# Moving the ternary quantisation of two weight matrices from GpSimd to VectorE in a two-layer decoder kernel

## The chip, the cores and the metric

The kernel runs on all 8 cores of one Trainium2 chip. Each core computes one batch element of 8; the weights are the same on every core. The metric is the device time in microseconds of the slowest core, as the median of several executions. TensorE does the matmuls, VectorE, ScalarE and GpSimd the elementwise work; each engine runs its own instructions in program order and waits for the others by semaphores.

## The reference, cut to what matters

The model is a two-layer decoder on x of shape (8, 128, 128), with a context of 120 rows per batch element:

```python
x = x + L0_attn(layernorm(x))                  # linear attention, 16 heads
x = x + L0_xattn(ctx, layernorm(x))            # cross-attention, 16 heads of 64, 120 context keys + 128 own keys
x = x + L0_ffn(layernorm(x))                   # 32 experts of width 64, the best 8 weighed, and a shared one
x = x + L1_attn(layernorm(x))                  # retention, 8 heads of 128, RoPE on 64 of them
x = x + L1_xattn(ctx, layernorm(x))            # cross-attention, 8 heads of 64
x = x + L1_ffn(layernorm(x))                   # ternary feed-forward

def ternary_linear(x, w):                      # in L1_ffn, for w_up (512, 128) and w_down (128, 512)
    alpha = mean(abs(w))
    w_t = sign(w) * (abs(w) > 0.5 * alpha)
    w_q = w + stop_gradient(w_t - w)           # the value is w_t, rounded through w
    x_norm = x / (rms(x) + 1e-8)
    return einsum('bsd,fd->bsf', x_norm, w_q)
```

So both weight matrices of the last stage have to be turned into {-1, 0, 1} on the chip, with a threshold that needs the mean over the whole matrix. They depend on the weights alone, not on x.

## The kernel before, in words

The program writes out one instruction stream per engine by hand. The order of the code is the order of execution on each engine, and semaphores tie the engines together. All weights are loaded by SyncE's queue at the start, in a fixed order. The stages follow each other since each needs the residual stream of the one before: linear attention, first cross-attention, experts, retention, second cross-attention, feed-forward. Between the stages TensorE runs matmuls on a tile of ones (`keep_warm`), which compute nothing that is used.

Cross-attention (`cross`, one function per engine) works in units of four heads: four units in the first (a = 0), two in the second (a = 1). For a unit TensorE computes a guard product (`guard`) whose row maxima VectorE takes (`maxima`, L885) and spreads on a diagonal (`diag`, L890); TensorE computes the scores (`scores`) and takes the maxima off (`take_off`, L501); ScalarE takes the exponentials (`exponentials`, L1179 and L1182) into `p_c` and `p_l`; TensorE weighs the values with them (`weigh`, L539) and sums the rows of the exponentials (`sums`, L519), for all units but the last from the sum `p_s` that GpSimd makes (`added`, L1329). ScalarE turns the row sums into their inverses by a logarithm and an exponential (`inverses`, L1190 and L1194). VectorE multiplies the weighed values by them (`normalise`, L901, its multiplications shown as L767), and TensorE projects the result (`project`, L548). In TensorE's order, `weigh(u - 1)` and `sums(u - 1)` follow `scores(u)` and `take_off(u)`; behind the loop stand the projections of all units but the last two, then `sums` and `weigh` of the last unit, then the two last projections. All row sums go to bank 7 of PSUM, so `sums` of a unit waits until the logarithm of the unit before has been read (`at_log`, L510).

ScalarE also makes two constant tiles for the experts, `ident_b` and `sel` (`repeater`, L1149 and L1150), behind the exponentials of unit 1 of the first cross-attention, and the sums of absolute values of the two ternary matrices (`absolutes`, L1158) behind those of unit 2. TensorE adds these sums up over the partitions behind the first cross-attention (L586). VectorE scales the total to the two thresholds `thr` and `thr_n` (L927, L928) in the normalisation that follows. GpSimd then makes the ternary weights in five steps per matrix (`ternary`, L1347): two comparisons, their difference, minus w, plus w. The first matrix (`up`) stands behind the keys of the second cross-attention, beside the experts; the second (`down`) stands behind the bias addition of the retention stage (L1366), beside the retention. TensorE waits for the second matrix ahead of the feed-forward (L725).

In the retention stage VectorE applies RoPE: for q and then k a product with the sines, a product with the cosines (L1008, shown as L767), both from PSUM, and an addition of the two products in SBUF (L1010, shown as L764). ScalarE applies SiLU to the parts that are not turned and then to the turned ones (L1264, L1265), and TensorE computes the scores from those.

## Time and profile before

| | |
|---|---|
| median of 3 executions | 112.53 us (112.41 to 112.81) |
| the profiled execution | 112.48 us |
| its span, slowest core (core 4) | 110.9 us |
| spans of the 8 cores | 108.9 to 110.9 us |
| busy: TensorE / VectorE / ScalarE / GpSimd | 95.7 / 54.9 / 51.0 / 34.0 us |

The profile records one execution on its slowest core, in microseconds from the first instruction. The time of an execution is longer than the span, since it holds what lies around the instructions too. A row of the timeline gives the start, the time it took, the engine (PE is TensorE, DVE VectorE, ACT ScalarE, POOL GpSimd), the line of the kernel, the operation, its output and inputs with their shapes, and in brackets the idle time of the engine before it with what ended that. Like instructions that follow each other are merged into a row with their count; the time then goes from the start of the first to the end of the last. The line of a helper function stands for all its callers: L329 is any single matmul, L764 an addition and L767 a multiplication on VectorE.

### The profile page before, as it was taken

How to read it: one execution, taken by the hardware profiler on the slowest of the kernel's cores; microseconds unless marked ns; L12 is line 12 of the kernel's file. 1: busy time of each engine (PE TensorE's matmuls, PEld its weight loads, DVE VectorE, ACT ScalarE, POOL GpSimd, SP SyncE). 2: the span in 40 equal slices, each digit the busy share in tenths (PEclk: the TensorE clock that was granted, in tenths of full speed). 3: DMA queues.
4: the chain of work that ended last, by engine and by line, in shares of the span. 5: the costliest groups of instructions: out<-in, count | busy, mean ns of one | idle time of the engine just before them, and what ended most of it. 6: DMA issues, size and time to landing. Idle time of an engine off the chain costs nothing.

```text
span 110.9 us, 2287 instructions; the slowest of 8 cores (108.9 to 110.9 us)
## 1 busy us (share of the span) xinstructions
PE 95.7 (86%) x725; PEld 71.3 (64%) x725; DVE 54.9 (49%) x169; ACT 51.0 (46%) x109; POOL 34.0 (31%) x38
## 2 busy tenths in 40 slices
PE   4962796399999989998999998995999998998990
PEld 1441772398768767865998974982954676574480
DVE  3483048206884711352678632695654397014332
ACT  1304095133448995167975100177930353554080
POOL 0211035200035060039998207983212100401000
PEclk9999579959999999999999999999999999999999
DMA  1899689999999710000000000000000000000000
GB/s 46 135 250 208 207 325 391 353 322 309 308 373 330 307 50 0 6 0 0 0 3 0 0 0 9 0 0 0 0 0 0 6 0 0 0 9 3 0 0 24
DMA packets 2878, 11.02 MB, mean 99 GB/s; under 512 B 442, under 2 KB 1458, under 8 KB 2226
## 3 DMA queue, kind: packets, MB, share of 16 engines
q1 hardware_dynamic: 2722, 10.79, 30.9%
q8 instruction: 6, 0.10, 0.3%
q10 hardware_dynamic: 144, 0.09, 0.3%
q14 instruction: 6, 0.05, 0.1%
HBM read 10.81 MB, written 0.07 MB: 98 GB/s over the span
## 4 chain that ended last, share of the span: by engine, by line
PE 56%; DVE 13%; issue 9%; ACT 7%; DMA 7%; SPq 2%; POOL 1%; POOLq 1%; DVEq 1%; ACTq 0%
PE psum L329 33%; DMA xat_sb<-xat 7%; PE psum L519 3%; PE psum L539 3%; PE psum L638 3%; DVE arena L764 2%; PE psum L548 2%; DVE nmax L885 2%; PE psum L501 2%; PE psum L487 2%; ACT ln_sum L1190 2%; PE psum L705 2%; DVE arena L767 1%; PE psum L349 1%; PE psum L490 1%
## 5 line engine op out<-in xcount | busy, mean ns | idle before, releaser
L329 PE MATMUL psum<-warm_b 128*128 128x512 bf16 (+1 forms) x70 | 18.6, 400 | 1.8 <-DVE warm_b L792 1.5
L329 PEld LDWEIGHTS psum<-warm_b 128*128 128x128 bf16 x70 | 7.0, 105 | 9.0 <-issue 4.6
L1329 POOL TENSOR_TENSOR p_s<-p_c,p_l 128x512 f32<-128x512 f32 x4 | 5.1, 1279 | 20.2 <-ACT p_l L1182 19.0
L1294 POOL TENSOR_TENSOR rstd<-ag,half_n 128x1 f32<-128x1 f32 x6 | 3.3, 552 | 21.6 <-DVE ag L777 17.4
L767 DVE TENSOR_TENSOR o_t<-psum,inverse 128x128 f32<-128x128 f32 x12 | 2.9, 286 | 12.8 <-ACT inverse L1194 12.8
L1103 ACT ACT_TABLE_LOAD x6 | 7.7, 1283 | 2.4 <-DVE v L806 2.3
L329 PE MATMUL psum<-hT,moe_sb 128*128 128x128 f32 (+1 forms) x68 | 8.4, 278 | 0.0
L329 PE MATMUL psum<-hT,xat_sb 128*128 128x128 f32 x48 | 7.5, 327 | 0.8 <-DVE hT L915 0.8
L329 PEld LDWEIGHTS psum<-hT,xat_sb 128*128 128x128 f32 x48 | 7.1, 239 | 1.4 <-issue 1.4
L329 PEld LDWEIGHTS psum<-hT,moe_sb 128*128 128x128 f32 (+1 forms) x68 | 7.8, 189 | 0.1
L885 DVE TENSOR_REDUCE nmax<-psum 128x4 f32<-128x992 f32 x6 | 7.1, 1186 | 0.5 <-PE psum L470 0.5
L1310 POOL TENSOR_TENSOR wv_lo<-xat_sb,wv_hi 128x512 fp32r<-128x512 f32 x3 | 3.8, 1271 | 10.7 <-ACT wv_hi L1129 10.7
L767 DVE TENSOR_TENSOR arena<-psum,rows_sb 128x512 f32<-128x512 f32 (+1 forms) x8 | 4.4, 554 | 3.5 <-PE psum L329 3.5
L1264 ACT ACTIVATE arena<-psum 64x512 f32<-64x512 f32 x2 | 1.2, 592 | 10.3 <-PE psum L329 10.2
L329 PEld LDWEIGHTS psum<-hT,ret_sb 128*128 128x128 f32 x48 | 5.4, 192 | 0.6 <-issue 0.6
L329 PE MATMUL psum<-hT,ret_sb 128*128 128x128 f32 x48 | 5.6, 276 | 0.1
L329 PE MATMUL psum<-c0T,xat_sb 128*128 128x120 f32 x16 | 3.6, 398 | 2.4 <-DMA xat_sb<-xat 2.4
L487 PE MATMUL psum<-aq,ak 64*120 64x128 f32 x48 | 5.2, 289 | 0.4 <-DVE nmax L885 0.4
L949 DVE SCALAR_TENSOR_TENSOR arena<-psum,con_sb,arena 128x128 f32<-128x128 f32 x16 | 4.7, 341 | 1.5 <-ACT arena L1243 1.5
L539 PE MATMUL psum<-p_c,v_c 120*64 120x128 f32 x48 | 5.0, 281 | 0.3 <-DVE o_t L767 0.3
L875 DVE CAST ak_r<-psum 128x512 fp32r<-128x512 f32 (+1 forms) x4 | 2.2, 558 | 6.0 <-PE psum L329 5.9
L487 PEld LDWEIGHTS psum<-aq,ak 64*120 64x120 f32 x48 | 3.6, 179 | 2.3 <-issue 2.3
(227 smaller groups left out, 212.3 us busy)
## 6 DMA issues: line engine op xcount, KB each, us to landing
xat_sb<-xat SPq DMA_DIRECT2D x4, 512.0 KB, 9.7
ret_sb<-ret SPq DMA_DIRECT2D x1, 2048.0 KB, 26.0
xat_sb<-xat SPq DMA_DIRECT2D x1, 1280.0 KB, 13.2
down_sb<-down SPq DMA_DIRECT2D x1, 1152.0 KB, 20.8
moe_sb<-moe SPq DMA_DIRECT2D x1, 1104.0 KB, 15.2
moe_sb<-moe SPq DMA_DIRECT2D x1, 1024.0 KB, 17.5
rows_sb<-rows SPq DMA_DIRECT2D x1, 632.0 KB, 11.7
ffn_sb<-ffn SPq DMA_DIRECT2D x1, 512.0 KB, 12.0
```

The costliest lines, as they stand in the source:

```text
L329: return mm(out, w, m, start=True, stop=True)
L487: mm(bank(b + h, rows=slice(0, S2))[:, i * S:(i + 1) * S], ak[half, p, 0:S2], aq[half, p, :], start=(i == 0), stop=False, skip_group_check ...
L519: last = mm(bank(7, 2 * S)[half, :], ones_f[0:rows_, 0:HD], p[0:rows_, 2 * h * S:2 * (h + 1) * S], start=(i == 0), stop=(i == len(parts) - 1),
L539: last = mm(weighed_in(a, u, i)[half, :], v[a][:, 4 * u + 2 * i + h, :], p[u % 2][0:rows_, at:at + S], start=((i == 0 or u == units - 1) a ...
L638: mm(bank(7, D), hw[:, j, i * S:(i + 1) * S], part(down, DOWN, "wd", (4 * j + i) * D, D), start=False, stop=False, skip_group_check=True)
L767: return V.tensor_tensor(out, a, b, ALU.mult)
L885: V.tensor_reduce(out, src, AX_X, ALU.max, negate=True).then_inc(s["at_max"], 1)
L949: V.scalar_tensor_tensor(out=out, in0=up, scalar=b, in1=g, op0=ALU.add, op1=ALU.mult)\
L1103: A(warm[:, at:at + 1], ones_f[0:1, 0:1], func)
L1294: P.tensor_tensor(rstd[:, 0:1], ag[:, 1:2], half_n[:], ALU.pow).then_inc(s["ln_rstd"], 1)
L1310: P.tensor_tensor(wv_lo[:, at], part(tile, table, "v", i * BANK, BANK), wv_hi[:, at].bitcast(F32), ALU.subtract).then_inc(s["wv_lo"], 1)
L1329: P.tensor_tensor(p_s[:], p_c[u % 2][:], p_l[u % 2][:], ALU.add).then_inc(s["at_added"], 1)
```

## The change

The ternary weights are made on VectorE, in three instructions per matrix: (w > t) - w, then (w < -t) minus that, then w minus that. The first matrix is made between the normalisations of units 1 and 2 of the first cross-attention. The first step of the second matrix stands between those of units 2 and 3, its other two steps behind the last product of the experts. GpSimd has no ternary work any more.

For this the absolute sums move on ScalarE from behind unit 2's exponentials to behind unit 0's, and `ident_b` and `sel` from behind unit 1 to behind the last inverse. TensorE's product that totals the sums moves from behind the cross-attention into `weigh(1)`, into two free columns of bank 6, and VectorE's thresholds move into `normalise(1)`. The first matrix has a scratch tile `t_gt` of its own.

The row sums of the last unit of each cross-attention go to bank 1 instead of bank 7, and do not wait for the logarithm of the unit before. Only semaphores are left out of the diff (`te_sum`, `te_gt`, `te_lt` go, `te_above`, `te_below` come).

```diff
...
@@ -226,7 +226,7 @@
         wabs, thr, thr_n = sb("wabs", [128, 2]), sb("thr", [128, 2]), sb("thr_n", [128, 2])
-        t_gt, t_lt = sb("t_gt", [128, DFF]), sb("t_lt", [128, DFF])
+        t_gt, t_lt = [sb(f"t_gt{i}", [128, DFF]) for i in range(2)], sb("t_lt", [128, DFF])
         t_abs = t_lt
         f_g, f_sq = (cut(i).rearrange("p (c t) -> p c t", c=CHUNKS) for i in range(2))
         share = sb("share", [128, 1])
@@ -279,6 +279,9 @@
         def added_no(a, u):
             return a * (UNITS[0] - 1) + u
+        def sums_in(a, u):
+            return bank(1 if u == UNITS[a] - 1 else 7, 2 * S)
         def weighed_in(a, u, i):
@@ -506,7 +509,7 @@
                     n = unit_no(a, u)
-                    if n:
+                    if 0 < u < units - 1:
                         pe.wait_ge(s["at_log"], n)
                     if u < units - 1:
                         pe.wait_ge(s["at_added"], added_no(a, u) + 1)
@@ -516,7 +519,7 @@
                         parts = ((p_c[u % 2], S2), (p_l[u % 2], S))
                     for i, (p, rows_) in enumerate(parts):
                         for h, half in enumerate(halves):
-                            last = mm(bank(7, 2 * S)[half, :], ones_f[0:rows_, 0:HD],
+                            last = mm(sums_in(a, u)[half, :], ones_f[0:rows_, 0:HD],
                                       p[0:rows_, 2 * h * S:2 * (h + 1) * S], start=(i == 0), stop=(i == len(parts) - 1),
                                       skip_group_check=True)
                     last.then_inc(s["at_sums"], 1)
@@ -532,6 +535,9 @@
                             pe.wait_ge(s["cx_v1_out"], 1)
                     if n:
                         pe.wait_ge(s["at_normed"], pair_no(a, 2 * u))
+                    if n == 1:
+                        pe.wait_ge(s["te_abs"], 2)
+                        one(bank(6, 2 * S + 2)[:, 2 * S:], ones_f[:], wabs[:])
                     for i in range(2):
                         for p, v, rows_ in ((p_c, v_c, S2), (p_l, v_l, S)):
                             for h, half in enumerate(halves):
@@ -582,8 +588,6 @@
-            pe.wait_ge(s["te_abs"], 2)
-            one(bank(1, 2), ones_f[:], wabs[:]).then_inc(s["te_sum"], 1)
             pe.wait_ge(s["xat1_in"], 16)
             for b, name in ((3, "k"), (4, "ks")):
                 for p in range(PAIRS[1]):
@@ -864,6 +868,23 @@
                 V.tensor_scalar(mrow[at:at + 1, :], mrow8[at:at + 1, :], -MASKED, MASKED, ALU.mult, ALU.add)
             V.tensor_scalar(mcol[:], mask8[:], -MASKED, MASKED, ALU.mult, ALU.add).then_inc(s["mask_ok"], 1)
+            def ternary(i, name, steps):
+                w = part(ffn, FFN, name)
+                for step in steps:
+                    if step == 0:
+                        dve.wait_ge(s["te_thr"], 1)
+                        V.scalar_tensor_tensor(out=t_gt[i][:], in0=w, scalar=thr[:, i:i + 1], in1=w, op0=ALU.is_gt,
+                                               op1=ALU.subtract).then_inc(s["te_above"], 1)
+                    if step == 1:
+                        dve.wait_ge(s["te_above"], i + 1)
+                        V.scalar_tensor_tensor(out=t_lt[:], in0=w, scalar=thr_n[:, i:i + 1], in1=t_gt[i][:], op0=ALU.is_lt,
+                                               op1=ALU.subtract).then_inc(s["te_below"], 1)
+                    if step == 2:
+                        dve.wait_ge(s["te_below"], i + 1)
+                        V.tensor_tensor(w, w, t_lt[:], ALU.subtract).then_inc(s["te_all" if i else "te_up"], 1)
             def cross(a, stage):
                 units = UNITS[a]
@@ -894,6 +915,11 @@
                 def normalise(u):
                     n = unit_no(a, u)
+                    if n == 1:
+                        dve.wait_ge(s["at_weighed"], pair_no(a, 2 * u + 1) + 1)
+                        total = bank(6, 2 * S + 2)[:, 2 * S:]
+                        V.tensor_scalar(thr[:], total, 0.5 / (D * DFF), None, ALU.mult)
+                        V.tensor_scalar(thr_n[:], total, -0.5 / (D * DFF), None, ALU.mult).then_inc(s["te_thr"], 1)
                     dve.wait_ge(s["at_inverse"], n + 1)
                     for i in range(2):
                         if i == 0 or u == units - 1:
@@ -906,8 +932,12 @@
                     maxima(u)
                     if u >= 2:
                         normalise(u - 2)
-                for u in range(units - 2, units):
-                    normalise(u)
+                if a == 0:
+                    ternary(0, "up", range(3))
+                normalise(units - 2)
+                if a == 0:
+                    ternary(1, "down", (0,))
+                normalise(units - 1)
             dve.wait_ge(s["la_out"], 1)
@@ -923,9 +953,6 @@
                                    op1=ALU.mult).then_inc(s["v_link"], 1)
             links[0] += 1
-            dve.wait_ge(s["te_sum"], 1)
-            V.tensor_scalar(thr[:], bank(1, 2), 0.5 / (D * DFF), None, ALU.mult)
-            V.tensor_scalar(thr_n[:], bank(1, 2), -0.5 / (D * DFF), None, ALU.mult).then_inc(s["te_thr"], 1)
             dve.wait_ge(s["v_link"], links[0])
             dve.wait_ge(s["ln_rstd"], OUTNORM + 1)
             dve.wait_ge(s["bias_ok"], 2)
@@ -996,6 +1023,8 @@
             hidden(QUADS, (0,))
             weighted(2)
             weighted(3)
+            dve.wait_ge(s["te_up"], 1)
+            ternary(1, "down", (1, 2))
             dve.wait_ge(s["mo_out"], 1)
@@ -1187,7 +1216,7 @@
                     act.wait_ge(s["at_sums"], n + 1)
                     if n:
                         act.wait_ge(s["at_inverse"], n)
-                    A(ln_sum[:], bank(7, 2 * S), ACT.Ln).then_inc(s["at_log"], 1)
+                    A(ln_sum[:], sums_in(a, u), ACT.Ln).then_inc(s["at_log"], 1)
                     if n:
                         act.wait_ge(s["at_normed"], pair_no(a, 2 * u))
                     act.wait_ge(s["at_log"], n + 1)
@@ -1207,11 +1236,11 @@
                     exponentials(u)
                     if u:
                         inverses(u - 1)
-                    if a == 0 and u == 1:
-                        repeater()
-                    if a == 0 and u == 2:
+                    if a == 0 and u == 0:
                         absolutes()
                 inverses(units - 1)
+                if a == 0:
+                    repeater()
                 if a == 1:
                     load_table(ACT.Gelu)
@@ -1344,27 +1373,9 @@
             pool.wait_ge(s["cx_k1_cos"], 1)
             pool.wait_ge(s["cx_k1_sin"], 1)
             P.tensor_tensor(ak[:, 0:PAIRS[1], 0:S2], kx[2][:], kx[3][:], ALU.add).then_inc(s["cx_k1_ok"], 1)
-            def ternary(i, name):
-                w, gt, lt = part(ffn, FFN, name), t_gt[:], t_lt[:]
-                pool.wait_ge(s["te_thr"], 1)
-                if i:
-                    pool.wait_ge(s["te_up"], 1)
-                P.tensor_scalar(gt, w, thr[:, i:i + 1], None, ALU.is_gt).then_inc(s["te_gt"], 1)
-                P.tensor_scalar(lt, w, thr_n[:, i:i + 1], None, ALU.is_lt).then_inc(s["te_lt"], 1)
-                pool.wait_ge(s["te_gt"], i + 1)
-                pool.wait_ge(s["te_lt"], i + 1)
-                P.tensor_tensor(gt, gt, lt, ALU.subtract).then_inc(s["p_link"], 1)
-                pool.wait_ge(s["p_link"], 2 * i + 1)
-                P.tensor_tensor(gt, gt, w, ALU.subtract).then_inc(s["p_link"], 1)
-                pool.wait_ge(s["p_link"], 2 * i + 2)
-                P.tensor_tensor(w, w, gt, ALU.add).then_inc(s["te_all" if i else "te_up"], 1)
-            ternary(0, "up")
             root(RETENTION)
             pool.wait_ge(s["ln_norm"], RETENTION)
             biased(3, "gnb")
-            ternary(1, "down")
             low_v(xat1, XAT1, 3)
             root(XATT1)
             low_h(2)
```

## Rows read from the trace of the kernel before

**Rows 1.** The page's chain that ended last: share of the span by engine

```profile
PE 56%; DVE 13%; issue 9%; ACT 7%; DMA 7%; SPq 2%; POOL 1%; POOLq 1%; DVEq 1%; ACTq 0%
```

**Rows 2.** Timeline of VectorE in the retention stage

```profile
70.80 0.69 DVE L767 TENSOR_TENSOR arena<-psum,rows_sb 128x512 f32<-128x512 f32 x1 [0.20 <-PE psum L329]
...
71.59 1.74 DVE L764 TENSOR_TENSOR arena<-arena 128x512 f32<-128x512 f32 x1
...
74.63 1.79 DVE L764 TENSOR_TENSOR arena<-arena 128x512 f32<-128x512 f32 x1
```

**Rows 3.** Timeline of GpSimd in the same stretch

```profile
71.51 1.27 POOL L1357 TENSOR_TENSOR t_gt<-t_gt,t_lt 128x512 f32<-128x512 f32 x1
...
74.60 1.27 POOL L1361 TENSOR_TENSOR ffn_sb<-ffn_sb,t_gt 128x512 f32<-128x512 f32 x1
```

**Rows 4.** Timeline of ScalarE in the same stretch

```profile
71.68 0.59 ACT L1264 ACTIVATE arena<-psum 64x512 f32<-64x512 f32 x1 [10.24 <-PE psum L329]
...
76.51 0.63 ACT L1264 ACTIVATE arena<-arena 64x512 f32<-64x512 f32 x1 [0.58 <-DVE arena L764]
```

**Rows 5.** Timeline of TensorE in the same stretch

```profile
68.67 5.59 PE L329 MATMUL psum<-hT,ret_sb 128*128 128x128 f32 x48
...
77.29 2.23 PE L329 MATMUL psum<-arena 128*128 128x128 f32 x16 [1.31 <-ACT arena L1264]
```

**Rows 6.** ScalarE in the first cross-attention: two rows of the timeline, and line L1158

```profile
34.78 0.38 ACT L1190 ACTIVATE ln_sum<-psum 128x256 f32<-128x256 f32 x1 [0.29 <-PE psum L519]
...
38.63 0.37 ACT L1190 ACTIVATE ln_sum<-psum 128x256 f32<-128x256 f32 x1
...
L1158 ACT ACTIVATE t_lt<-ffn_sb x2: 615/622/629, 39.4 to 40.2; 128x512 f32<-128x512 f32 x2
```

**Rows 7.** Timeline of VectorE in the first cross-attention

```profile
39.68 0.49 DVE L767 TENSOR_TENSOR o_t<-psum,inverse 128x128 f32<-128x128 f32 x2 [1.45 <-ACT inverse L1194]
...
43.06 0.49 DVE L767 TENSOR_TENSOR o_t<-psum,inverse 128x128 f32<-128x128 f32 x2 [2.89 <-ACT inverse L1194]
...
45.17 0.49 DVE L767 TENSOR_TENSOR o_t<-psum,inverse 128x128 f32<-128x128 f32 x2 [1.63 <-ACT inverse L1194]
```

**Rows 8.** Timeline of TensorE in the first cross-attention

```profile
34.08 0.60 PE L519 MATMUL psum<-p_s,ones_f 128*64 128x256 f32 x4
...
37.63 0.60 PE L519 MATMUL psum<-p_s,ones_f 128*64 128x256 f32 x4
...
40.31 0.44 PE L539 MATMUL psum<-p_c,v_c 120*64 120x128 f32 x4 [0.34 <-DVE o_t L767]
...
46.13 0.28 PE L329 MATMUL psum<-wabs,ones_f 128*128 128x2 f32 x2
...
46.27 2.02 PE L329 MATMUL psum<-c1T,xat_sb 128*128 128x120 f32 x16
```

**Rows 9.** Timeline of TensorE in the second cross-attention

```profile
97.21 0.65 PE L519 MATMUL psum<-p_c,ones_f 120*64 120x256 f32 x4 [0.38 <-ACT ln_sum L1190]
...
98.27 0.44 PE L539 MATMUL psum<-p_c,v_c 120*64 120x128 f32 x4
...
100.24 0.68 PE L548 MATMUL psum<-xat_sb,o_t 128*128 128x128 f32 x4 [0.23 <-DVE o_t L767]
```

**Rows 10.** VectorE's groups by line and shape: busy us, mean ns of one | idle before

```profile
L922 DVE SCALAR_TENSOR_TENSOR xn<-psum,ag,rows_sb 128x128 f32<-128x128 f32 x1 | 0.3, 350 | 0.1
...
L932 DVE SCALAR_TENSOR_TENSOR res<-xn,rstd,resb 128x128 f32<-128x128 f32 x1 | 0.4, 351 | 0.3 <-POOL rstd L1294 0.3
...
L767 DVE TENSOR_TENSOR diag<-con_sb,nmax 128x512 fp32r<-128x512 f32 x6 | 4.2, 692 | 0.6
...
L767 DVE TENSOR_TENSOR o_t<-psum,inverse 128x128 f32<-128x128 f32 x12 | 2.9, 286 | 12.8 <-ACT inverse L1194 12.8
```

**Rows 11.** Timeline of VectorE behind the experts

```profile
65.91 0.30 DVE L772 BATCH_NORM_STATS2 st<-psum 128x6 f32<-128x128 f32 x1 [1.86 <-PE psum L667]
```

**Rows 12.** Timeline of VectorE in the second cross-attention

```profile
97.64 0.49 DVE L767 TENSOR_TENSOR o_t<-psum,inverse 128x128 f32<-128x128 f32 x2 [3.85 <-ACT inverse L1194]
```

More of the change, by code:

```diff
@@ L119 @@
     "re_out", "gn_var", "gn_ln", "gn_rstd",
-    "te_abs", "te_sum", "te_thr", "te_gt", "te_lt", "te_up", "te_all", "ff_root", "ff_up", "ff_g", "ff_sq", "ff_ms", "ff_rms", "ff_dn",
+    "te_abs", "te_thr", "te_above", "te_below", "te_up", "te_all", "ff_root", "ff_up", "ff_g", "ff_sq", "ff_ms", "ff_rms", "ff_dn",
     "y_ok",
```

## The prediction

> **What bounds the kernel now.** The chain that ended last comes first: 56% of it is TensorE and 13% VectorE [rows 1]. TensorE is fed by hand in a fixed order and padded with warming matmuls, so a step gains only where TensorE or the engine that feeds it next waits for that step. GpSimd is 1% of the chain, so its ternary steps gain nothing by merely being removed; they matter if they hold somebody up. So I read stage by stage, engine beside engine, and three places stand out.
>
> In the retention stage, VectorE's two RoPE additions of two SBUF tensors, 128x512, take 1.74 and 1.79 us [rows 2], where a product with a PSUM operand of that size takes 0.69. Beside them GpSimd runs additions of the second ternary matrix [rows 3]. The first ends at 71.51+1.27=72.78 and the VectorE addition 0.55 later; the last ends at 75.87 and the VectorE addition 0.55 later, at 76.42. The equal 0.55 says that VectorE stood still until GpSimd was done. ScalarE's SiLU at 76.51 starts 0.09 behind the second addition [rows 4], and TensorE, idle 1.31 us, starts the scores 0.78 behind that [rows 5]. This is the step that ends the stage.
>
> In the first cross-attention, ScalarE makes `ident_b` and `sel` ahead of unit 2's exponential, so the logarithm of unit 1 starts only at 38.63, with no idle time ahead of it [rows 6], its normalisation at 39.68 [rows 7], and TensorE's weighing of unit 2 at 40.31 after 0.34 idle [rows 8]. In the second cross-attention the last row sums wait for the bank's reader: 0.38 idle behind the logarithm before 97.21 [rows 9].
>
> **First cross-attention.** `sel` and `ident_b` go behind unit 3, so unit 2's exponential runs some 0.7 us earlier and no longer holds the logarithm of unit 1. That then follows its row sums, which start at 37.63 [rows 8]. Sums lead to their logarithm in 0.70 (unit 0: 34.08 to 34.78, released by TensorE [rows 6, 8]). TensorE has one product more ahead of them, the total of the absolute sums, 0.14 from its start to the next matmul's (46.13 to 46.27). So 37.63+0.14+0.70=38.47 instead of 38.63: gain 0.16, and normalisation at 39.52, weighing at 40.15. Without that wait TensorE would be free at 40.31-0.34+0.14=40.11, so no more can be had here. The units behind it are a chain of the same lengths and shift by 0.16. At the end the old product, 0.14, leaves TensorE's way too, and TensorE runs without a gap from there to the next transposition. Sum here: **0.30**.
>
> This needs cover for what is added. ScalarE: the absolute sums, 2x0.62 and readouts, 1.43 in all [rows 6], start at 32.1 between the exponentials of units 0 and 1; unit 1's moves from 33.31 to 33.53, still ahead of the logarithm at 34.78, which waits for TensorE. The weights were issued at 10.0 and landed 12 us later, so the wait for them is long met. TensorE's wait for the sums (ready at 33.5) stands ahead of the weighing at 36.7. `sel` and `ident_b` take 2.1 from 44.9; the next ScalarE copy starts at 47.5 and shifts to 47.2. VectorE: the thresholds, two of 0.15, run in the idle 1.45 ahead of 39.68 [rows 7]; their old place was idle too.
>
> The ternary steps are the unknown: no two-tensor operation with a scalar of 128x512 is in the trace. At 128x128 it takes 0.351, a product 0.286, and the product takes 0.692 at 128x512 [rows 10]; so 0.692+0.065=**0.75** is taken, the low bound being the product's 0.69. With 0.10 from a step to one that needs it (70.80+0.69 to 71.59), the first matrix takes 0.75+0.10+0.75+0.10+0.69=2.39, from 40.0 to 42.4. The normalisation of unit 2, formerly at 43.06 after 2.89 idle [rows 7], is wanted at 42.8: covered. GpSimd must not hold these steps as it held RoPE: its `resb` addition, 40.17 to 40.64 behind the last `p_s`, in GpSimd's timeline, moves with unit 2's exponential to end by 39.9, just ahead. The second matrix's first step, 0.75, fills 1.63 idle ahead of 45.17. If the first cover fails, weighing and projection of unit 3 are late next.
>
> **Experts.** Nothing of the removed GpSimd work (the first matrix at 54.4 to 61.7) stands on a path: VectorE's products there read PSUM, at 0.34 and 0.69 as elsewhere. Two VectorE steps come in ahead of the wait for the experts' sum: 0.75+0.10+0.69, with 0.10 in front 1.64, into 1.86 idle [rows 11]. Cost nothing, 0.2 in hand. What queues behind them is the statistics, then the whole next stage. The added wait for the first matrix is met 20 us before. FEED needs the second matrix only at 104.
>
> **Retention.** GpSimd is free, so the additions are taken at 0.69. TensorE delivers q and k in 48 matmuls, six groups in 68.67 to 74.1 [rows 5], 0.905 each, and a reader starts 0.3 behind a group (71.68 for the third [rows 4]). The first addition ends at 72.28. ScalarE does its four q SiLUs by 74.2 and the k group from 74.40: two of 0.62 to 75.64. VectorE multiplies k at 72.61 and 73.51 and adds from 74.3 to 75.0. So the next bound is ScalarE behind TensorE's last k group: the waiting SiLU starts at 75.64 instead of 76.51. Gain **0.87**, not the 1.4 by which the addition is earlier. Bounds: nothing (if the additions stay slow) to 0.9 (TensorE's delivery).
>
> **Second cross-attention.** The last sums go to bank 1 and start at 96.65, when TensorE is free, not 97.21. The logarithm, 1.52 behind, comes at 98.2 instead of 98.7 and the normalisation at 99.2 instead of 99.80. But the weighing must wait for the first unit's normalisation, 97.64 to 98.13 [rows 12], and so still starts at 98.27 [rows 9]. Weighing takes 1.03 and the first projection 0.55, so the last projection can start at 99.85 instead of 100.24. Gain **0.39**; bounds 0.1 and 0.6. In the first cross-attention the last sums were held by TensorE's order, so the bank gives nothing there.
>
> **Sum.** 0.30+0.87+0.39=1.56. The profiled execution took 112.48, a span of 110.9 and 1.58 around it; that gives 110.92, and on the median of 112.53, 110.97: **111.0 us**.
>
> **Rivals.** (1) *Two-tensor steps with a scalar run at half rate on f32 SBUF inputs.* 384 columns cost 0.692-0.286=0.41, so 512 more cost 0.55 and a step 1.30. The first matrix ends at 43.5, unit 2's normalisation is 0.44 late, the second matrix's step ends at 45.2 and the first gain shrinks to nothing; the two steps behind the experts take 2.19 into 1.86, a loss of 0.31 after rounding. 112.53-1.56+0.30+0.31=111.6. Against it: with two SBUF tensors the operation takes 0.351, with one in PSUM 0.350 [rows 10]; half rate would add 0.14. Chance 0.09. The Trainium skill, "Vector Engine (DVE) Microarchitecture Reference", section 7 "Points that are easy to get wrong", states that this instruction halves its throughput with two SBUF sources that are not bf16; by that rule the time is this rival's, and the trace's equal pair speaks against it.
>
> (2) *The retention stage keeps its length*, because the additions wait for something else than GpSimd or ScalarE ends the stage anyway. Only 0.30 and 0.39 are left: 112.53-0.69=111.8. The equal 0.55 speaks against it, the tight ScalarE order for it. Chance 0.12.
>
> (3) *Slower:* 1.76 us is simply what VectorE needs for two SBUF tensors of 128x512, GpSimd or not. Then a step takes 1.82, the first matrix 5.6, to 45.6; unit 3's normalisation starts at 47.95 instead of 45.17, a loss of 2.78-0.14; the two steps at the experts lose 3.8-1.9=1.9; retention gains nothing and the second cross-attention its 0.39. 112.5+2.64+1.9-0.39=116.7. It turns into a loss from about 1.25 us a step. Against it: `diag`, two SBUF inputs, 0.692 [rows 10]. Chance 0.03.
>
> **Numbers.** The forecast, within 0.4 of 111.0, has 0.72, the rivals 0.09, 0.12 and 0.03, and 0.04 is left for more gain than I see. The range reaches up over rivals 1 and 2 to 111.9, and down by the upper bounds of the gains (0.03 and 0.21) and 0.25 for the spread of the runs (112.41 to 112.81) to 110.5. About 0.3% (0.34 us) is what a measurement of this kernel can tell from no change: faster 0.94, the same 0.03 (a quarter of rival 2, where the first cover fails with it), slower 0.03.
>
> **What would show it.** RoPE additions of 0.69; the SiLU of the turned k 0.65 to 1 us closer to the retention matmuls; ternary steps of 0.75; the statistics behind the experts still released by TensorE; normalisations of units 2 and 3 still released by ScalarE; the second cross-attention's last sums with no wait. Wrong if a ternary step stands directly ahead of a late normalisation or of those statistics.

## The result and the profile after

The changed kernel takes **110.88 us** (median of 3 executions, 110.78 to 110.91) against 112.53; the ratio estimated from these executions is 0.9845, with a 95% interval of 0.9801 to 0.9888. 111.0 was predicted. The profiled execution took 110.78, its slowest core is core 6 with a span of 109.2. Some executions, with a lower TensorE clock on part of the cores, take 114 to 121 us; no time given here is of these, and the trace of e1, which comes from one of 114.83, is read on core 4, which kept its clock.

The same program on two cores differs by up to 4 us at the start, where it waits for its weights, so spans don't compare stages. Lengths between fixed instructions of one trace do: from the first weighing matmul on, each stage has the same length on all cores within 0.04 us. The stages below are measured so. The brackets give when an instruction starts, before and after; a row without a start begins where the row above ends.

| from | to | before | after | |
|---|---|---|---|---|
| first weighing, first cross-attention (33.15; 33.01) | its statistics (46.40; 46.22) | 13.25 | 13.21 | -0.04 |
| | statistics behind the experts (65.91; 65.50) | 19.51 | 19.28 | -0.23 |
| | first retention matmul (68.67; 68.24) | 2.76 | 2.74 | -0.02 |
| | group sums behind the retention (81.48; 80.13) | 12.81 | 11.89 | -0.92 |
| | first weighing, second cross-attention (94.88; 93.56) | 13.40 | 13.43 | +0.03 |
| | its statistics (101.03; 99.40) | 6.15 | 5.84 | -0.31 |
| | the output tile (108.66; 106.95) | 7.63 | 7.55 | -0.08 |
| sum | | 75.51 | 73.94 | -1.57 |

The page of after, busy time and the chain by engine:

```profile
PE 96.5 (88%) x725; PEld 71.8 (66%) x725; DVE 56.8 (52%) x175; ACT 51.3 (47%) x109; POOL 19.8 (18%) x28
...
PE 68%; DVE 9%; DMA 7%; issue 6%; ACT 4%; SPq 2%; POOLq 1%; POOL 1%; DVEq 0%; ACTq 0%
```

GpSimd lost 14.2 us of busy time. VectorE gained 1.9: the six ternary steps take 4.37, the RoPE additions 2.15 less, and the rest is overlap, since a row can start some 0.1 before the one ahead of it ends and busy time counts that once. VectorE's share of the chain fell from 13 to 9% [rows 1], TensorE's rose to 68%.

**Retention.** Timelines of VectorE, ScalarE and TensorE after (core 6, as all of after below):

```profile
71.16 0.69 DVE L768 TENSOR_TENSOR arena<-arena 128x512 f32<-128x512 f32 x1
...
73.84 0.69 DVE L768 TENSOR_TENSOR arena<-arena 128x512 f32<-128x512 f32 x1
```
```profile
73.93 0.59 ACT L1293 ACTIVATE arena<-psum 64x512 f32<-64x512 f32 x1 [0.30 <-PE psum L332]
...
75.16 0.63 ACT L1293 ACTIVATE arena<-arena 64x512 f32<-64x512 f32 x1
```
```profile
68.24 5.60 PE L332 MATMUL psum<-hT,ret_sb 128*128 128x128 f32 x48
...
75.94 2.23 PE L332 MATMUL psum<-arena 128*128 128x128 f32 x16 [0.39 <-ACT arena L1293]
```

Both RoPE additions take 0.69 instead of 1.74 and 1.79 [rows 2]. The second is done at 74.53, and yet the SiLU that reads it starts at 75.16, with no idle time in its row: ScalarE, which got the part of k that isn't turned only at 73.93, from TensorE, is the bound now. From the first retention matmul to the scores it is 75.94-68.24=7.70; before, 77.29-68.67=8.62 [rows 5].

**First cross-attention and experts.** Timelines of VectorE and TensorE after, then one row of TensorE before:

```profile
39.90 0.76 DVE L878 SCALAR_TENSOR_TENSOR t_gt<-ffn_sb,thr 128x512 f32<-128x512 f32 x1
40.76 0.75 DVE L882 SCALAR_TENSOR_TENSOR t_lt<-ffn_sb,thr_n,t_gt 128x512 f32<-128x512 f32 x1
41.62 0.69 DVE L886 TENSOR_TENSOR ffn_sb<-ffn_sb,t_lt 128x512 f32<-128x512 f32 x1
42.88 0.49 DVE L771 TENSOR_TENSOR o_t<-psum,inverse 128x128 f32<-128x128 f32 x2 [0.57 <-ACT inverse L1223]
43.28 0.74 DVE L878 SCALAR_TENSOR_TENSOR t_gt<-ffn_sb,thr 128x512 f32<-128x512 f32 x1
44.99 0.49 DVE L771 TENSOR_TENSOR o_t<-psum,inverse 128x128 f32<-128x128 f32 x2 [0.97 <-ACT inverse L1223]
...
63.56 0.74 DVE L882 SCALAR_TENSOR_TENSOR t_lt<-ffn_sb,thr_n,t_gt 128x512 f32<-128x512 f32 x1
64.41 0.69 DVE L886 TENSOR_TENSOR ffn_sb<-ffn_sb,t_lt 128x512 f32<-128x512 f32 x1
65.50 0.30 DVE L776 BATCH_NORM_STATS2 st<-psum 128x6 f32<-128x128 f32 x1 [0.40 <-PE psum L671]
```
```profile
36.47 0.34 PE L332 MATMUL psum<-wabs,ones_f 128*128 128x2 f32 x2
36.74 0.44 PE L545 MATMUL psum<-p_c,v_c 120*64 120x128 f32 x4
...
37.67 0.60 PE L522 MATMUL psum<-p_s,ones_f 128*64 128x256 f32 x4
...
40.13 0.44 PE L545 MATMUL psum<-p_c,v_c 120*64 120x128 f32 x4
...
45.95 1.94 PE L332 MATMUL psum<-c1T,xat_sb 128*128 128x120 f32 x16
47.73 1.02 PE L332 MATMUL psum<-xat_sb,c1T 128*120 128x512 f32 x2
```
```profile
48.13 0.59 PE L329 MATMUL psum<-xat_sb,c1T 128*120 128x512 f32 x1
```

A ternary step with a comparison takes 0.74 to 0.76, the last step of a matrix, a plain subtraction, 0.69. Behind the steps stand normalisations that still wait for ScalarE (0.57 and 0.97 left of 2.89 and 1.63 [rows 7]) and statistics that still wait for TensorE (0.40 left of 1.86 [rows 11]). All added VectorE work is covered.

**Second cross-attention.** Timelines of TensorE, VectorE, GpSimd and ScalarE after:

```profile
95.57 0.65 PE L522 MATMUL psum<-p_c,ones_f 120*64 120x256 f32 x4
...
97.07 0.44 PE L545 MATMUL psum<-p_c,v_c 120*64 120x128 f32 x4 [0.41 <-DVE o_t L771]
...
98.10 1.19 PE L554 MATMUL psum<-xat_sb,o_t 128*128 128x128 f32 x8
```
```profile
90.44 1.18 DVE L906 TENSOR_REDUCE nmax<-psum 128x4 f32<-128x992 f32 x1
92.08 0.69 DVE L771 TENSOR_TENSOR diag<-con_sb,nmax 128x512 fp32r<-128x512 f32 x1 [0.46 <-DVE nmax L906]
```
```profile
93.14 1.28 POOL L1358 TENSOR_TENSOR p_s<-p_c,p_l 128x512 f32<-128x512 f32 x1 [6.32 <-ACT p_l L1211]
```
```profile
92.00 0.59 ACT L1211 ACTIVATE p_l<-psum 128x512 f32<-128x512 f32 x1
...
97.11 0.38 ACT L1219 ACTIVATE ln_sum<-psum 128x256 f32<-128x256 f32 x1 [0.85 <-PE psum L522]
```

The last row sums wait for nothing (0.38 before [rows 9]); the weighing behind them now waits 0.41 for the first unit's normalisation, and the two projections run as one. Two starts are odd: `diag` follows `nmax`, on its own engine, after 0.46 (before, 0.11), and GpSimd's `p_s` starts 0.55 behind the end of `p_l` at 92.59 (before, 0.21). They become the subject of the last four experiments.

### The profile page after: what moved, and what is told of

It reads as the page before. It is cut to its first block, busy times and chain, and to the rows that moved or that the text cites. A ratio compares the mean times of both kernels' runs of the same rounds, so it can differ in the third digit from the quotient of the medians.

```text
span 109.2 us, 2276 instructions; the slowest of 8 cores (105.4 to 109.2 us)
## 1 busy us (share of the span) xinstructions
PE 96.5 (88%) x725; PEld 71.8 (66%) x725; DVE 56.8 (52%) x175; ACT 51.3 (47%) x109; POOL 19.8 (18%) x28
## 4 chain that ended last, share of the span: by engine, by line
PE 68%; DVE 9%; DMA 7%; issue 6%; ACT 4%; SPq 2%; POOLq 1%; POOL 1%; DVEq 0%; ACTq 0%
PE psum L332 38%; DMA xat_sb<-xat 7%; PE psum L545 5%; PE psum L504 3%; PE psum L490 3%; PE psum L642 3%; PE psum L522 3%; PE psum L554 3%; DVE nmax L906 2%; PE psum L493 2%; PE psum L709 2%; PE psum L352 1%; PE psum L358 1%; SPq L300 1%; ACT L1132 1%
## 5 line engine op out<-in xcount | busy, mean ns | idle before, releaser
L332 PE MATMUL psum<-warm_b 128*128 128x512 bf16 (+1 forms) x70 | 18.8, 402 | 1.7 <-DVE warm_b L796 1.5
L332 PEld LDWEIGHTS psum<-warm_b 128*128 128x128 bf16 x70 | 7.0, 105 | 8.9 <-issue 4.5
L332 PE MATMUL psum<-hT,moe_sb 128*128 128x128 f32 (+1 forms) x68 | 8.4, 278 | 0.0
L332 PE MATMUL psum<-hT,xat_sb 128*128 128x128 f32 x48 | 7.5, 327 | 0.8 <-DVE hT L945 0.8
L332 PEld LDWEIGHTS psum<-hT,xat_sb 128*128 128x128 f32 x48 | 7.1, 239 | 1.4 <-issue 1.4
L332 PEld LDWEIGHTS psum<-hT,moe_sb 128*128 128x128 f32 (+1 forms) x68 | 7.8, 189 | 0.1
L332 PEld LDWEIGHTS psum<-hT,ret_sb 128*128 128x128 f32 x48 | 5.4, 192 | 0.6 <-issue 0.6
L332 PE MATMUL psum<-hT,ret_sb 128*128 128x128 f32 x48 | 5.6, 277 | 0.1
L332 PE MATMUL psum<-c0T,xat_sb 128*128 128x120 f32 x16 | 3.9, 425 | 1.5 <-DMA xat_sb<-xat 1.5
```

What stands on the lines that cost most here:

```text
L332: return mm(out, w, m, start=True, stop=True)
```

## The experiments

**Is GpSimd the whole of the retention gain?** e7 is the kernel before without these steps; it leaves the second matrix as loaded, so its output is not the model's.

```diff
@@ gpsimd
-            ternary(1, "down")
@@ tensor
-            pe.wait_ge(s["te_all"], 1)
+            pe.wait_ge(s["te_up"], 1)
```

> The kernel before, without the ternary steps of the second matrix on GpSimd (left out altogether: the feed-forward uses w_down as loaded). If they cost 0.92 us by holding the RoPE additions: additions of 0.69, and the retention stage 11.55 instead of 12.47, all else as before. If the stage got shorter for another part of the change: 12.47.

Measured: both additions 0.69; first retention matmul to group sums 11.89, to the first warming matmul 11.55 (before 12.47), both as in the changed kernel; every other stage as before; first weighing to output 74.58 instead of 75.51. So the five GpSimd steps beside the retention cost 0.93 there and nothing elsewhere. The time, 112.24 us in one execution, doesn't show this gain by itself: its slowest core began the first weighing only at 33.83, before at 33.15.

**By what do they cost it?** e1 puts the same five steps back into the changed kernel, on a tile that nobody reads any more; three others put only one kind of step there.

```diff
             biased(3, "gnb")
+            pool.wait_ge(s["te_thr"], 1)
+            P.tensor_scalar(t_gt[0][:], p_s[:], thr[:, 1:2], None, ALU.is_gt)...
+            P.tensor_scalar(t_lt[:], p_s[:], thr_n[:, 1:2], None, ALU.is_lt)...
+            P.tensor_tensor(t_gt[0][:], t_gt[0][:], t_lt[:], ALU.subtract)...
+            P.tensor_tensor(t_gt[0][:], t_gt[0][:], p_s[:], ALU.subtract)...
+            P.tensor_tensor(p_s[:], p_s[:], t_gt[0][:], ALU.add)...
             low_v(xat1, XAT1, 3)
```

> The changed kernel, with the five GpSimd steps of the second matrix put back beside the retention stage, on scratch tiles (VectorE still makes the weights). If GpSimd's two-input additions hold VectorE's additions of two SBUF tensors: the two RoPE additions go from 0.69 back to about 1.75 us each, ending 0.55 behind a GpSimd addition, the waiting SiLU starts about 0.9 later, and the time is 111.8. If the additions became fast for another reason, they stay at 0.69 and the time at 110.9.

Timelines of VectorE, GpSimd and ScalarE in e1 (core 4):

```profile
73.14 0.69 DVE L768 TENSOR_TENSOR arena<-arena 128x512 f32<-128x512 f32 x1
```
```profile
73.46 1.50 POOL L1387 TENSOR_TENSOR p_s<-p_s,t_gt 128x512 f32<-128x512 f32 x1 [0.49 <-POOL t_gt L1385]
```
```profile
71.93 0.63 ACT L1293 ACTIVATE arena<-arena 64x512 f32<-64x512 f32 x1 [0.55 <-DVE arena L768]
...
73.23 0.59 ACT L1293 ACTIVATE arena<-psum 64x512 f32<-64x512 f32 x1
```

Measured: the first RoPE addition 1.75, the second 0.69; first retention matmul to group sums 12.27, to the first warming matmul 11.93; 110.6 us, one time. The stage is 0.38 longer, less than half of what was expected, and the trace says why: the last GpSimd addition began at 73.46, after 0.49 idle instead of 0.14, and found VectorE's running (73.14 to 73.83); this time GpSimd's took 1.50. Before, GpSimd's had begun at 74.60 and VectorE's at 74.63 [rows 2, 3]. In these rows whoever begins first goes through, and the other stands. The 0.38 is the first addition's alone: the SiLU of the turned q waits 0.55 for it, and ScalarE comes to k that much later, with no idle time. The other 0.54 of the 0.92 hung on the second addition, and so on GpSimd's lead of 0.03.

```diff
+            for i in range(6):
+                P.tensor_tensor((t_gt[0], t_lt)[i % 2][:], p_s[:], p_s[:], ALU.add)...
```

> The changed kernel with six GpSimd additions of 128x512, one behind the other without gaps, on scratch beside the retention stage. If a GpSimd addition that has begun holds VectorE's additions of two SBUF tensors: both RoPE additions take more than 0.69, up to 0.69+1.27, and end some 0.55 behind the end of a GpSimd addition; the retention stage (first of its 48 matmuls to the first warming matmul behind it) is 11.9 to 12.5 us instead of 11.55. If they are independent: 0.69 each and 11.55.

Timelines of VectorE and of GpSimd in e1b (core 4):

```profile
70.73 1.22 DVE L768 TENSOR_TENSOR arena<-arena 128x512 f32<-128x512 f32 x1
...
73.41 0.99 DVE L768 TENSOR_TENSOR arena<-arena 128x512 f32<-128x512 f32 x1
```
```profile
70.36 1.04 POOL L1383 TENSOR_TENSOR t_lt<-p_s 128x512 f32<-128x512 f32 x1
71.36 1.49 POOL L1383 TENSOR_TENSOR t_gt<-p_s 128x512 f32<-128x512 f32 x1
72.82 1.04 POOL L1383 TENSOR_TENSOR t_lt<-p_s 128x512 f32<-128x512 f32 x1
```

Each VectorE addition ends 0.54 to 0.55 behind the GpSimd addition in whose course it began (71.40 to 71.95, 73.86 to 74.40), as before. But the stage keeps its 11.89: the additions take 0.53 and 0.30 longer, and ScalarE isn't ready for their results any earlier. This is the direct sign that ScalarE, not VectorE, ends the stage now.

```diff
+            for i in range(5):
+                P.tensor_scalar((t_gt[0], t_lt)[i % 2][:], p_s[:], thr[:, 1:2], None, ALU.is_gt)...
```

> The same place, but GpSimd runs five comparisons with one SBUF tensor and a per-partition threshold (1.57 us each) and no addition. If only GpSimd's instructions with two tensor inputs hold VectorE: RoPE additions 0.69, stage 11.55. If any GpSimd instruction that reads SBUF does: additions above 0.69, stage 11.9 to 12.5.

Timelines of VectorE and of GpSimd in e2b (core 4):

```profile
68.79 0.97 DVE L768 TENSOR_TENSOR arena<-arena 128x512 f32<-128x512 f32 x1
...
71.47 0.69 DVE L768 TENSOR_TENSOR arena<-arena 128x512 f32<-128x512 f32 x1
```
```profile
68.53 1.56 POOL L1383 TENSOR_SCALAR t_gt<-p_s,thr 128x512 f32<-128x512 f32 x1
...
71.61 1.98 POOL L1383 TENSOR_SCALAR t_gt<-p_s,thr 128x512 f32<-128x512 f32 x1
```

A comparison, with one SBUF tensor, also holds VectorE, but the addition takes only 0.28 longer and ends (69.76) ahead of the comparison (70.09). The second addition began first, and the comparison took 0.42 longer. The stage keeps its length, 11.90.

```diff
+            for i in range(16):
+                P.memset((t_gt[0], t_lt)[i % 2][:], 1.0)...
```

> The same place, but GpSimd only writes: sixteen memsets of 128x512. If GpSimd's reading is what holds VectorE: RoPE additions 0.69, stage 11.55. If any GpSimd work on SBUF does: additions above 0.69 where they overlap memsets, stage 11.7 to 12.5.

Measured: both additions 0.69 under memsets of 0.53 that run on without a gap; stage 11.90. So what holds VectorE's additions is GpSimd's reading: instructions that only write leave them at 0.69. The Trainium skill, "SBUF — State Buffer", section "Who interferes with whom", states that a VectorE instruction with two SBUF inputs contends with a GpSimd instruction that reads SBUF and not with one that only writes, and that the order of issue decides who blocks. The additions (in e1 1.75 and 0.69, by who began first), the comparisons (0.97 and 0.69) and the memsets (0.69) agree with that. How long the first holds the other differs in the rows: GpSimd's additions to their end, the comparison for 0.28.

**The bank.** e4 undoes it in the changed kernel.

```diff
         def sums_in(a, u):
-            return bank(1 if u == UNITS[a] - 1 else 7, 2 * S)
+            return bank(7, 2 * S)
...
-                    if 0 < u < units - 1:
+                    if n:
                         pe.wait_ge(s["at_log"], n)
```

> The changed kernel with the last row sums back in bank 7 and waiting for the logarithm before. If the bank is worth what the prediction's term says: TensorE idles ahead of the last sums of the second cross-attention again and the time is 0.3 to 0.4 more, 111.2 to 111.3. If the wait for the first unit's normalisation ends the stage anyway: 110.9.

Timeline of TensorE in e4 (core 6):

```profile
94.10 0.65 PE L522 MATMUL psum<-p_c,ones_f 120*64 120x256 f32 x4 [0.40 <-ACT ln_sum L1219]
```

The wait is back, and the second cross-attention, from first weighing to statistics, takes 6.26 instead of 5.84; the first cross-attention keeps its 13.20. The bank is worth 0.42, more than the 0.31 by which the change shortened this stage, so something else in the change lengthened it. The time is 111.82 us (111.60 to 111.93), 0.9917 of the kernel before (0.9866 to 0.9968); that is 0.94 above the changed kernel, but 0.77 of it lies ahead of the first weighing of the slowest core (33.78 instead of 33.01).

**ScalarE's order.** e5 puts `ident_b` and `sel` back behind unit 1.

```diff
                     if u:
                         inverses(u - 1)
+                    if a == 0 and u == 1:
+                        repeater()
...
-                if a == 0:
-                    repeater()
```

> The changed kernel with the copies ident_b and sel back behind unit 1's exponentials. By the prediction's term the weighing of unit 2 moves 0.16 later; and GpSimd's p_s and resb additions move 0.7 later, into the first ternary steps, so one of these waits too. If the first matrix then misses its cover, the weighing of unit 3 is late as well: from the first weighing of the first cross-attention to the retention's first matmul 35.4 to 36.0 us instead of 35.23. If ScalarE's order does not matter: 35.23.

Measured: first cross-attention 13.25 instead of 13.20, first weighing to output 73.98 instead of 73.93; one time of 110.27 us, within the spread of the start. The order is worth 0.05, not the 0.16 of the forecast. GpSimd's `resb` addition fell beside a ternary step here and took 0.97 instead of 0.46; the step kept its 0.74.

**How much cover was left behind the experts?** e8 adds a third step there, on scratch.

```diff
+            V.scalar_tensor_tensor(out=t_gt[0][:], in0=part(ffn, FFN, "up"), scalar=thr[:, 0:1],
+                                   in1=part(ffn, FFN, "up"), op0=ALU.is_gt, op1=ALU.subtract)
             ternary(1, "down", (1, 2))
```

> The changed kernel with one more comparison step of 0.75 us on VectorE ahead of the two behind the experts, its result on scratch. If the two steps lie in idle time of which 0.40 is left: the statistics start 0.35 to 0.5 later, no longer released by TensorE, and from the first weighing to the retention's first matmul it is 35.6 to 35.7 us instead of 35.23. If more cover is there than the trace shows: 35.23.

Timeline of VectorE in e8 (core 6):

```profile
64.08 0.69 DVE L886 TENSOR_TENSOR ffn_sb<-ffn_sb,t_lt 128x512 f32<-128x512 f32 x1
64.69 0.29 DVE L776 BATCH_NORM_STATS2 st<-psum 128x6 f32<-128x128 f32 x1
```

The statistics follow the last step with no wait, and the stage up to them is 0.17 longer (19.46 instead of 19.29), less than the 0.35 to 0.5 expected. A step adds 0.67 to VectorE here (62.56 to 63.23), so 0.50 of cover had been left; 74.09 from first weighing to output, 111.15 us.

**The odd starts.** In e1, e1b, e2b and e3b, `p_s` of the second cross-attention starts 0.2 behind `p_l`, with more GpSimd instructions ahead of it, and the second cross-attention takes 5.71 instead of 5.84. In e8, one instruction more on VectorE was enough for `diag` to follow `nmax` at 0.11. So the four last runs only add tiny instructions that nobody uses: four memsets at VectorE's start (e9), six on GpSimd behind the retention's bias addition (e10), three one-element copies on ScalarE behind the group normalisation (e11), all of them (e12).

```diff
+            V.memset(rms[:, 0:1], 0.0)
...
+            for i in range(6):
+                P.memset(t_gt[0][0:1, i:i + 1], 1.0)
...
+            for i in range(3):
+                A(t_gt[0][0:1, 500 + i:501 + i], ones_f[0:1, 0:1], ACT.Copy)
```

> The changed kernel with four tiny memsets more at the start of VectorE, where it has time. In the changed kernel the diagonal of the second unit of the second cross-attention starts 0.46 behind its maxima on all cores, in the kernel before 0.11. If this pause belongs to a place in VectorE's list of instructions: it moves to an instruction a few earlier in the program, and the diagonal follows at 0.11. If it belongs to the data or the other engines: it stays at 0.46.

> The changed kernel with six one-element memsets more on GpSimd behind the bias addition of the retention stage, in idle time; nothing uses them. Theory: the 0.34 us by which GpSimd's addition of the two exponentials in the second cross-attention starts late belongs to a place in GpSimd's list of instructions; with six instructions more ahead of it, it starts 1.14 instead of 1.48 us behind the start of the second exponential's tile is written (0.21 instead of 0.55 behind its end), as in the kernel before, and the second cross-attention from first weighing to statistics takes 5.71 instead of 5.84. Rival: the ternary work that left GpSimd does it in another way (its long steps kept something warm); then the addition stays 0.55 behind and the stage at 5.84. First weighing to y 73.80 or 73.92.

> The changed kernel with three one-element copies more on ScalarE in the idle time behind the group normalisation's exponential; nothing uses them. Theory: the 0.3 us by which the last logarithm of the second cross-attention starts late (1.54 us behind the start of its row sums, 1.22 to 1.25 elsewhere) belongs to a place in ScalarE's list; it then starts 1.22 behind. The stage gains nothing or 0.05 by that, since the weighing ends with the inverse. Rival: the logarithm waits for something of this stage (the sums themselves, or the earlier exponential); then it stays at 1.54. Stage 5.79 to 5.84 either way.

> The changed kernel with both of these and four tiny memsets more at VectorE's start. Theory: the three delays move away together; second cross-attention from first weighing to statistics 5.65 to 5.71 instead of 5.84, group sums to first weighing 13.37 instead of 13.43, first weighing of the first cross-attention to y 73.7 to 73.8 instead of 73.92, time 110.7 to 110.8 against 110.9, 0.983 of the kernel before. Rival: the delays go to other places of the lists and cost there as much as they gave: 73.9, 110.9.

Timelines of VectorE in e9 (core 0), of GpSimd in e10 and of ScalarE in e11 (both core 6):

```profile
89.13 1.18 DVE L910 TENSOR_REDUCE nmax<-psum 128x4 f32<-128x992 f32 x1
90.42 0.69 DVE L771 TENSOR_TENSOR diag<-con_sb,nmax 128x512 fp32r<-128x512 f32 x1
```
```profile
91.87 1.28 POOL L1358 TENSOR_TENSOR p_s<-p_c,p_l 128x512 f32<-128x512 f32 x1 [5.97 <-ACT p_l L1211]
```
```profile
95.65 0.42 ACT L1223 ACTIVATE inverse<-ln_sum 128x256 f32<-128x256 f32 x1 [0.39 <-ACT ln_sum L1219]
96.32 0.38 ACT L1219 ACTIVATE ln_sum<-psum 128x256 f32<-128x256 f32 x1 [0.26 <-PE psum L522]
```

All three delays moved.

- e9: `diag` follows `nmax` at 0.11; the second cross-attention begins 0.03 to 0.05 earlier, but takes 5.87 instead of 5.84, and the output comes at 73.93 as without it; 111.27 us.
- e10: `p_s` starts 0.20 behind `p_l` (by the starts 0.79 instead of 1.14; the two larger figures of the expectation were wrong), the second cross-attention takes 5.71 and the output comes at 73.81 instead of 73.93; 110.66 us, one time.
- e11: the last logarithm starts 1.24 behind its sums instead of 1.54, but the pause of 0.3 went one instruction up, ahead of the first unit's inverse, for which everything waits: second cross-attention 6.10, output at 74.21, 111.19 us. That is outside what either theory said.
- e12: VectorE's and GpSimd's gains and ScalarE's loss together, 5.98, output at 74.03, 111.24 and 111.49 us: no gain. The theory of e12 was wrong since it took a pause for something that goes away. It goes elsewhere.

So each pause belongs to a place in its engine's list. In e11 the three copies push ScalarE's list by three entries; the last logarithm and the inverse ahead of it are three entries apart (each has two waits in front), so the pause kept its number in the list.

What pauses? All weights have landed by then, and still the DMA engines move something. Windows of 1 us, after (core 6) and e10 (core 6): busy time of TensorE, its weight loads, VectorE, ScalarE and GpSimd with the number of instructions, the granted clock, and in the last two columns DMA share and GB/s:

```profile
91.00:92.00 1.00, 0.63 (x6) 0.26 (x6) 0.63 (x1) 0.49 (x1) 0.00 (x0) 1.00 0.00 0
92.00:93.00 1.00, 1.00 (x17) 0.84 (x15) 0.69 (x1) 0.59 (x2) 0.00 (x0) 1.00 0.03 8
93.00:94.00 1.00, 1.00 (x10) 0.64 (x12) 0.00 (x0) 0.28 (x1) 0.86 (x1) 1.00 0.03 8
```
```profile
78.00:79.00 1.00, 1.00 (x11) 0.96 (x10) 0.00 (x0) 0.80 (x2) 0.71 (x1) 1.00 0.02 8
...
92.00:93.00 1.00, 1.00 (x9) 0.63 (x10) 0.00 (x0) 0.20 (x1) 1.00 (x1) 1.00 0.02 8
93.00:94.00 1.00, 1.00 (x18) 0.71 (x14) 0.00 (x0) 0.89 (x2) 0.16 (x1) 1.00 0.00 0
```

8 GB/s over 1 us is 8 KB. After, such a transfer comes shortly behind each pause (times by windows of 0.2 us): at 92.6 behind VectorE's (to 92.08), at 93.6 behind GpSimd's (to 93.14) and at 98.0 behind ScalarE's (to 97.11). In e10, VectorE's pause stays, and so does its transfer (92.0, pause to 91.16); GpSimd's moved from behind `p_s` to 78.4, beside `wv_lo` (from 77.44), three instructions ahead of `p_s`, where it delays nothing. ScalarE's came at 96.2 in e11 (pause to 95.65). In e1 one of 8 KB comes at 74.0, behind the 0.49 idle of GpSimd that ended at 73.46 and decided that run. The page lists two queues of kind "instruction" with six packets each, 0.10 and 0.05 MB, so packets of 8 KB are the second queue's. So the pause is most likely the engine stepping from one block of its instructions to the next, the transfer the block fetched behind it; no run shows this more directly. The Trainium skill, "Runtime: NRT & Kernel Launch", section "Instruction fetch mechanics", describes such a refill in blocks of 16 KiB and calls the cost of a crossing mostly hidden; here the transfers behind the pauses are of 8 KB, and three crossings show as pauses of 0.3 to 0.35 us.

## Why the prediction came out

**Retention, 0.87: measured 0.92**, alone in e7 0.93 by the whole length. The reading of the equal 0.55 held: e1, e1b and e3b show GpSimd's reads as the cause. The next bound was named rightly, ScalarE behind TensorE's last k group (e1b).

**Ternary step, 0.75: measured 0.74 to 0.76.** Rival 1 falls with it. The rule of the Trainium skill that stands beside that rival ("Vector Engine (DVE) Microarchitecture Reference", section 7 "Points that are easy to get wrong"), half throughput of this instruction with two SBUF sources that are not bf16, is not borne out by these steps, whose tensors are both f32 in SBUF: a plain subtraction of the same size takes 0.69. Rival 3 falls by the RoPE additions of 0.69, rival 2 by e7.

**First cross-attention, 0.30: measured 0.29 to the first retention matmul, but made up otherwise.** ScalarE's order was to give 0.16 and gave 0.05 (e5; 0.04 in the table). Two sizes failed. The first is the price of the product that totals the absolute sums, taken as 0.14, its distance to the next matmul's start. Ahead of unit 1's weighing that distance is 0.27 (36.47 to 36.74), and counted from the first weighing, the sums of unit 1 start at 37.67-33.01=4.66 instead of 37.63-33.15=4.48 [rows 8], 0.18 later. The second and larger one is the lead of these sums to their logarithm: it was read from unit 0 as 0.70 and is 0.76 for unit 1 (38.43), where ScalarE is idle just as then; why it is longer no run shows. So the logarithm was 0.06 earlier, not 0.16. What was lost came back at the stage's end by the same price: from the product's former place to L332's `xat_sb,c1T` it was 48.13-46.13=2.00 and is 47.73-45.95=1.78, a gain of 0.22 instead of 0.14. The other 0.08 lies in the matmul behind the product, the first of the 16 with `c1T`, which took 0.35 there and takes 0.27 now.

**Experts, nothing: right**, but 0.50 were in hand, not 0.2 (e8): the steps follow each other closer than their durations.

**Second cross-attention, 0.39: measured 0.31.** The mechanism was right, the size missed something that was in no view of the kernel before. The four combinations: bank 7 without GpSimd's pause 6.15 (before), bank 7 with it 6.26 (e4), bank 1 with it 5.84 (after), bank 1 without it 5.71 (e10). The bank gives 0.42 to 0.44; the pause, which came ahead of `p_s` when GpSimd had ten instructions fewer, takes 0.11 to 0.13 of it.

The last stage is 0.08 shorter, which was not forecast. It lies between the copy of the sum and the aggregation of its statistics on VectorE (0.27 before, 0.19 after), in all runs that start from the changed kernel and not in e7. VectorE's pause is the likely reason: six instructions shorter, VectorE's list has the place that is now ahead of `diag` about at that aggregation, the seventh instruction behind it, and in the kernel before a transfer of 8 KB comes at 102.2, behind the aggregation at 101.51, where after has none. Ahead of `diag` the same pause costs 0.03 to 0.05 on the way to the second cross-attention (table, e9), which wasn't forecast either.

So the terms missed by about -0.11 (ScalarE's order), +0.08 (its stage's end), +0.05, -0.08, +0.08 and -0.03, and that the sum, 1.56, came within 0.01 of the table's 1.57 is in part their cancelling, which is luck.

## What to carry to other kernels

Where an elementwise operation takes twice its usual time, look at what the neighbour engine does: an end at the same distance (0.55 us here) behind the neighbour's end, twice, points to contention and not to length, and the gain of removing it runs only to the next engine in line (0.92 of the 1.46 by which the second addition ended earlier). A sum of small terms can come out while its terms don't: measure each stage between fixed instructions, since the start of the span moves by as much as the change is worth, or more. Where an engine's instructions become fewer or more, starts elsewhere in its list may shift by a third of a microsecond, as they did here.

## What the hardware showed that was not expected

- Pauses of 0.3 to 0.35 us at a place in an engine's instruction list, with 8 KB of transfer behind them, moved by three to six tiny instructions ahead of it (by a single one in e8): worth 0.13 us one way (e10) and -0.26 the other (e11). Padding gave the best version of all, e10, by 0.12 in its stage lengths; its total, 110.66 once, can't be told from 110.88.
- GpSimd and VectorE, both reading SBUF, hold each other by who starts first, even with a lead of 0.03 us by the rows; GpSimd additions hold VectorE's additions to their end, the comparison for 0.28, memsets not at all.
- A TensorE product of two columns cost more than its distance to the next start, 0.14: 0.22 at its old place, of which 0.08 in the matmul behind it, and 0.18 at its new one.
